# Attention scores and values of one Trainium2 kernel: row groups in turn, tile 1's rope summed on TensorE, and another order around the softmax

## The chip, the cores and the metric

The kernel runs on the 8 cores of one Trainium2 chip. Each core takes 8 of the 64 batch elements and works alone; no core talks to another. The metric is the device time of the slowest core in microseconds (us). The engines are TensorE (PE; PEld is its weight load), VectorE (DVE), ScalarE (ACT), GpSimd (POOL), and SyncE (SP), which only issues DMAs. They run side by side and wait for each other through semaphores.

## What is computed

```python
def cond(x, embedding, ...):               # per batch element a mix of 8 channel matrices
    att = softmax(mlp(embedding))
    out = einsum('boi,bih->boh', einsum('bk,koi->boi', att, weight), x) + (att @ bias_k)[:, :, None]
def attn(h):                               # h: (64, 32, 512); 32 heads of 16
    q = (h @ Wq).reshape(B, S, H, Dh)
    kv_latent = h @ Wc                     # 64 wide
    k = (kv_latent @ Wk).reshape(B, S, H, Dh)
    v = (kv_latent @ Wv).reshape(B, S, H, Dh)
    q = q * cos + rotate_half(q) * sin
    k = k * cos + rotate_half(k) * sin
    probs = softmax(einsum('bqhd,bkhd->bhqk', q, k) / sqrt(Dh))
    return einsum('bhqk,bkhd->bqhd', probs, v).reshape(B, S, H * Dh) @ Wo
x = x + attn(cond(x, ...))
x = x + ffn(conv1d(x, weight, groups=4) + context)   # ffn: x @ W.T + b and a gated mix of 4 low-rank terms
```

## The kernel before

A core holds its 8 batch elements of 32 tokens as two tiles (t = 0, 1) of 128 tokens; 4 batch elements stand in one tile, 32 rows each. Everything is written out by hand: each engine has its list of steps, in the order in which it does them, and waits on semaphores. PSUM has 8 banks, four named A, BB, CC, DD for each tile; the same bank serves many steps one after the other.

The steps that matter here, in PE's order:

- `latent(t)` gives kv_latent, transposed, twice one above the other (rows 0 to 63 and 64 to 127 hold the same 64 values) in `ps_lat(t)`. ACT's `latent_copy(t)` rounds all 128 rows into `lat_parts` and then copies the first 64 exactly into `lat`; DVE's `latent_low(t)` turns rows 64 to 127 of `lat_parts` into the rest that rounding left.
- `keys(t)`, `queries(...)` give k and q. The queries of tile 1 are made of three products of rounded parts, `queries_high`, `queries_rest` and `queries_low` (L325, L330, L335), which use `hid_hi`, `hid_lo`, `wq_hi` and `wq_lo`; ACT makes the `hi` parts, POOL the `lo` parts one after the other.
- `values(t)` (L355): 16 fp32 matmuls of 64 rows into 32 columns each, `lat` of one batch element against a quarter of `wv_sb`. The output partitions, and with them the array's column group, go round in fours. ACT's `value_copy(t)` takes the bank to `val`, from which SP's 4 DMAs for each tile spread it into `val_blk`.
- Rope on DVE, three operations for each of q and k and each tile: `rot` = times cos (L624), a second product with sin into a PSUM bank (L627), and their sum (L632). `turn` (L364) transposes the sum on PE by four 128x128 steps; ACT copies the result into `q_t`, or with four masks into the key blocks `k_blk`.
- `scores(t, half)` (L378): 16 fp32 matmuls of 64 rows into 32 columns. Half 0 reads rows 0 to 63 of `q_t` and `k_blk` (the heads that stand there), half 1 rows 64 to 127, so each half lies in one row group of 64 rows of the array; each writes a bank of its own. Within a half the column groups go round in fours.
- For each (t, half) DVE does `score_max` (L642) and `score_shift` (L646), ACT `prob_exp` (L813), PE `turn_prob` (L387), ACT `prob_copy` (L817) and PE `attend` (L400), which also reads `val_blk`. DVE's `attention_norm` follows.
- Then come the output projection, the residual, a step that turns 32-row pieces (L435, 16 fp32 matmuls over 4 row groups and 4 column groups), the convolution and the feed-forward part, none of which the change touches.

Of the kernel before, what the change touches and what calls it, by code (L numbers as in the profile page):

```python
# [10 lines left out]
P = 128  # L11
# [41 lines left out]
def build(nc, condition, mixing, x_tok, latent_w, wk, wq, wv, tables, wo, late, wf, wlora, out):  # L53
# [10 lines left out]
    with ctx:  # L64
# [25 lines left out]
        wq_sb, wk_sb = sb("wq_sb", [P, NP, F]), sb("wk_sb", [P, F])  # L90
        wv_sb = sb("wv_sb", [LAT, F])
        wk_hi, wk_lo = sb("wk_hi", [P, F], f32r), sb("wk_lo", [P, F], f32r)
# [21 lines left out]
        hid = sb("hid", [P, T, NP, P])  # L114
        q_rot, k_rot = sb("q_rot", [P, T, F]), sb("k_rot", [P, T, F])
        q_t = sb("q_t", [P, T, NC, P])
        k_blk = sb("k_blk", [P, T, HH, NC, P])
        lat = sb("lat", [LAT, T, P])
        lat_parts = sb("lat_parts", [P, T, P], f32r)
# [31 lines left out]
        def ps_k(t): return bank(t, DD)  # L151
        def ps_v(t): return bank(t, BB)
        def ps_tk(t): return bank(t, A)
# [71 lines left out]
        @block.sync  # L225
        def _(sp):

            sp.dma_start(condition_sb[:, :], condition).then_inc(condition_in, 16)
            sp.dma_start(mixing_sb[:, :], mixing).then_inc(mixing_in, 16)
            for t in range(T):  # L230
                sp.dma_start(x_in[:, t, :], x_tok[:, t, :]).then_inc(x_in_loaded[t], 16)
            sp.dma_start(latent_sb[:, :], latent_w).then_inc(latent_in, 16)
            sp.dma_start(wk_sb[:, :], wk).then_inc(wk_in, 16)
            sp.dma_start(wq_sb[:, 0:NP // 2, :], wq[:, 0:NP // 2, :]).then_inc(wq_in[0], 16)
            sp.dma_start(tables_sb[:, :], tables).then_inc(tables_in, 16)
            sp.dma_start(wv_sb[:, :], wv).then_inc(wv_in, 16)
            sp.dma_start(wq_sb[:, NP // 2:NP, :], wq[:, NP // 2:NP, :]).then_inc(wq_in[1], 16)
            for n in range(2):
                sp.dma_start(wo_raw[n], wo[:, NC // 2 * n:NC // 2 * (n + 1), :]).then_inc(wo_in[n], 16)
            sp.dma_start(late_sb[:, :], late).then_inc(late_in, 16)  # L240
            sp.dma_start(wf_raw[:, :, :], wf).then_inc(wf_in, 16)
            sp.dma_start(wlora_raw[:, :], wlora).then_inc(wlora_in, 16)

            for t in range(T):
                sp.wait_ge(val_ready, t + 1)
# [12 lines left out]
        def _(pe):  # L258
# [62 lines left out]
            def queries_high():  # L321
                pe.wait_ge(hid_hi_ready, 1)
                for q in range(NP):
                    pe.wait_ge(wq_hi_ready, q + 1)
# [21 lines left out]
            def values(t):  # L346

                if t == 0:
                    pe.wait_ge(wv_in, 16)
                pe.wait_ge(lat_ready, t + 1)  # L350
                pe.wait_ge(lat_lo_ready, t + 1)
                pe.wait_ge(bias_ready, t + 1)
                for b in range(NB):
                    for e in range(HH):
                        mm = pe.matmul(ps_v(t)[C * e:C * e + C, b * P:(b + 1) * P], lat[:, t, C * b:C * b + C],  # L355
                                       wv_sb[:, e * P:(e + 1) * P], start=True, stop=True)
                mm.then_inc(v_mm, 1)

            def turn(t, roped, rot, acc, turned):
# [6 lines left out]

            def scores(t, half):

                if half == 1:
                    pe.wait_ge(val_ready, t + 1)  # L370
                if half == 0:
                    pe.wait_ge(q_t_ready, t + 1)
                    pe.wait_ge(k_blk_ready, HH * (t + 1))
                rows = slice(HALF * half, HALF * half + HALF)
                for c in range(NC):
                    for b in range(NB):
                        tok = slice(C * b, C * b + C)
                        mm = pe.matmul(ps_scores(t, half)[tok, c * HH * C:(c + 1) * HH * C], q_t[rows, t, c, tok],  # L378
                                       k_blk[rows, t, :, c, tok], start=True, stop=True)
                mm.then_inc(s_mm, 1)  # L380

            def turn_prob(t, half):

                pe.wait_ge(p_exp, 2 * t + half + 1)
                for c in range(NC):
# [123 lines left out]
            turn(0, q_roped, q_rot, ps_tq(0), q_turned)  # L509
            queries_low()  # L510
            values(1)
            scores(0, 0)
            scores(0, 1)
            turn(1, q_roped, q_rot, ps_tq(1), q_turned)
            scores(1, 0)
            turn_prob(0, 0)
            scores(1, 1)
            attend(0, 0)
# [37 lines left out]
        def _(dve):  # L556
# [83 lines left out]
            def score_max(t, half):  # L640
                dve.wait_ge(s_mm, 2 * t + half + 1)
                dve.tensor_reduce(s_max[:, t, own(half)], score_rows(t, half), AX.X, ALU.max).then_inc(s_max_ready, 1)  # L642
# [99 lines left out]
            rope(0, q_parts, q_rot, ps_q_sin(0), q_roped)  # L742
            rope_parts(1, q_mm, ps_q(1), q_rot, ps_q_sin(1), q_parts)
            rope(1, q_parts, q_rot, ps_q_sin(1), q_roped)
            score_max(0, 0)
# [32 lines left out]
        def _(act):  # L778
# [3 lines left out]

            def latent_copy(t):
                act.wait_ge(lat_mm, t + 1)
                act.activation(lat_parts[:, t, :], ps_lat(t), ACT.Copy).then_inc(lat_hi_ready, 1)
                act.activation(lat[:, t, :], ps_lat(t)[0:LAT, :], ACT.Copy).then_inc(lat_ready, 1)

            def value_copy(t):
                act.wait_ge(v_mm, t + 1)
                if t == 0:  # L790
                    act.wait_ge(val_set, 1)
                act.activation(val[:, t, :, :].rearrange("p b (a d) -> p (b a) d", d=DV)[:, :, 0:D],
                               ps_v(t).rearrange("p (h d) -> p h d", d=D), ACT.Copy).then_inc(val_ready, 1)

# [81 lines left out]
            act.wait_ge(wk_in, 16)  # L876
            act.activation(wk_hi[:, :], wk_sb[:, :], ACT.Copy).then_inc(wk_hi_ready, 1)
            latent_copy(0)
            latent_copy(1)
            hidden_high()  # L880
            act.wait_ge(wq_in[0], 16)
# [11 lines left out]
            wo_high(2)  # L893
            wo_high(3)
            query_copy(1)
            prob_exp(0, 0)
            prob_copy(0, 0)
            prob_exp(0, 1)
# [179 lines left out]
```

## Time and profile before

| | us |
|---|---|
| three runs | 61.41, 62.3, 62.4; median 62.3 |
| the profiled execution | 60.63 |
| its span on the slowest core (core 1) | 58.8 |
| the other cores | 58.1 to 58.5 |
| busy: PE, PEld, DVE, ACT, POOL | 52.9, 40.9, 30.8, 29.0, 27.3 |

The span is the time from a core's first to its last instruction; 1.83 us of the profiled execution's time lie around it. A number such as 16.48 is a moment on core 1, in us from the span's start. A record is one PE instruction of the trace; an fp32 matmul leaves two, a matmul of rounded parts or a transpose one. The granted TensorE clock was 1.000 on all eight cores.

### The profile page before, as it was taken

The numbers are of one execution on the slowest core, as the hardware profiler recorded it, in microseconds if no ns is written. First come the engines' busy times: TensorE is split into PE (matmuls) and PEld (weight loads), VectorE is DVE, ScalarE is ACT, GpSimd is POOL, SyncE is SP. The second block draws the span as 40 slices with busy tenths as digits, with TensorE's granted clock in tenths as the row PEclk, the third lists the DMA queues.
The fourth block names the chain that finished last, engine by engine and source line by source line (L and its number), as shares of the span: only waits on it lengthen the run. The fifth ranks groups of instructions, "written<-read, shape, count | busy, mean of one in ns | idle before, by whom it ended". The sixth has DMA issues, their size and how long they took to land.

```text
span 58.8 us, 1558 instructions; the slowest of 8 cores (58.1 to 58.8 us)
## 1 busy us (share of the span) xinstructions
PE 52.9 (90%) x650; PEld 40.9 (70%) x650; DVE 30.8 (52%) x71; ACT 29.0 (49%) x64; POOL 27.3 (46%) x28
## 2 busy tenths in 40 slices
PE   4999958999999999995995999999999999999920
PEld 1335707997466667974773887785879999999900
DVE  2000478695996480899987438440613832452520
ACT  4503930455999997497247790940501405242000
POOL 6932019993599999439300008199400173500000
PEclk9999999999999999999999999999999999999999
DMA  0756799899989997202240000000000000000342
GB/s 0 209 85 190 273 201 237 214 307 373 384 212 274 314 261 141 73 11 52 59 85 0 11 0 0 6 11 0 0 0 0 0 11 0 0 0 0 116 152 89
DMA packets 3799, 6.39 MB, mean 109 GB/s; under 512 B 430, under 2 KB 2350, under 8 KB 3664
## 3 DMA queue, kind: packets, MB, share of 16 engines
q1 hardware_dynamic: 3504, 6.03, 37.6%
q10 hardware_dynamic: 288, 0.26, 1.3%
q8 instruction: 5, 0.08, 0.6%
q14 instruction: 2, 0.02, 0.2%
HBM read 5.21 MB, written 0.52 MB: 98 GB/s over the span
## 4 chain that ended last, share of the span: by engine, by line
PE 83%; DMA 5%; DVE 4%; ACT 3%; issue 1%; DVEq 0%
PE ps L447 9%; PE ps L378 6%; PE ps L317 6%; DMA condition_sb<-in_condition 5%; PE ps L400 4%; PE ps L387 4%; PE ps L364 4%; PE ps L426 4%; PE ps L415 4%; PE ps L292 3%; PE ps L464 3%; PE ps L355 3%; PE ps L311 3%; PE ps L473 3%; PE ps L468 3%; PE ps L421 3%
## 5 line engine op out<-in xcount | busy, mean ns | idle before, releaser
L942 POOL TENSOR_TENSOR wf_lo<-wf_raw,wf_hi 128x512 fp32r<-128x512 f32 x4 | 5.1, 1299 | 8.3 <-ACT wf_hi L868 8.3
L447 PE MATMUL ps<-late_sb,x_ph 128*128 128x128 f32 x48 | 5.8, 277 | 0.0
L447 PEld LDWEIGHTS ps<-late_sb,x_ph 128*128 128x128 f32 x48 | 5.5, 192 | 0.3 <-issue 0.2
L942 POOL TENSOR_TENSOR wq_lo<-wq_sb,wq_hi 128x512 fp32r<-128x512 f32 x4 | 5.0, 1270 | 1.7 <-ACT wq_hi L868 1.7
L951 POOL TENSOR_TENSOR conv_lo<-conv,conv_hi 128x512 fp32r<-128x512 f32 x2 | 2.5, 1270 | 6.5 <-ACT conv_hi L832 6.5
L262 PE MATMUL ps<-const-bfloat16-1.0 128*128 128x512 bf16 x10 | 4.2, 553 | 0.8 <-PEq L1070 0.8
L803 ACT ACTIVATE k_blk<-ps,mixing_sb 128x512 f32<-128x512 f32 x8 | 4.8, 684 | 0.0
L378 PE MATMUL ps<-k_blk,q_t 64*32 64x128 f32 x128 | 3.7, 271 | 0.7 <-ACT q_t L808 0.7
L317 PE MATMUL ps<-wq_sb,hid 128*128 128x512 f32 x8 | 3.8, 592 | 0.0
L378 PEld LDWEIGHTS ps<-k_blk,q_t 64*32 64x32 f32 x128 | 3.0, 106 | 1.1 <-ACT q_t L808 0.9
L967 POOL MEMSET val_blk<- 128x4352 f32 x1 | 3.7, 3720 | 0.0
L817 ACT ACTIVATE prob_t<-ps 128x512 f32<-128x512 f32 x4 | 2.3, 596 | 2.6 <-PE ps L387 2.6
L946 POOL TENSOR_TENSOR wo_lo<-wo_tail,wo_hi 128x512 fp32r<-128x512 f32 x2 | 2.5, 1274 | 1.8 <-ACT wo_hi L872 1.8
L292 PE MATMUL ps<-mix_blk,x_in 128*128 128x128 f32 x16 | 2.4, 281 | 0.9 <-DVE mix_blk L591 0.9
L400 PE MATMUL ps<-val_blk,prob_t 128*32 128x68 f32 x128 | 2.5, 223 | 0.7 <-ACT prob_t L817 0.7
L832 ACT ACTIVATE conv_hi<-conv 128x512 fp32r<-128x512 f32 x2 | 1.3, 631 | 3.8 <-DVE conv L678 3.8
L292 PEld LDWEIGHTS ps<-mix_blk,x_in 128*128 128x128 f32 x16 | 2.0, 191 | 1.4 <-DVE mix_blk L591 1.4
L624 DVE TENSOR_TENSOR q_rot<-ps,tables_sb 128x512 f32<-128x512 f32 x2 | 1.4, 692 | 3.0 <-PE ps L335 1.7
L713 DVE TENSOR_TENSOR q_rot<-ps,k_rot 128x256 f32<-128x256 f32 x4 | 1.6, 421 | 2.6 <-PE ps L486 2.6
L400 PEld LDWEIGHTS ps<-val_blk,prob_t 128*32 128x32 f32 x128 | 2.0, 108 | 1.3 <-ACT prob_t L817 1.1
L642 DVE TENSOR_REDUCE s_max<-ps 128x16 f32<-128x512 f32 x4 | 2.7, 686 | 0.3 <-PE ps L378 0.2
L646 DVE TENSOR_TENSOR prob<-ps,s_max 128x512 f32<-128x512 f32 x4 | 2.8, 691 | 0.1
(125 smaller groups left out, 125.7 us busy)
## 6 DMA issues: line engine op xcount, KB each, us to landing
wq_sb<-in_wq SPq DMA_DIRECT2D x2, 512.0 KB, 9.1
wf_raw<-in_wf SPq DMA_DIRECT2D x1, 1024.0 KB, 15.0
val_blk<-val SPq DMA_DIRECT2D x8, 68.0 KB, 4.1
x_in<-in_x_tok SPq DMA_DIRECT2D x2, 256.0 KB, 6.9
conv<-in_wo SPq DMA_DIRECT2D x1, 512.0 KB, 10.2
wo_tail<-in_wo SPq DMA_DIRECT2D x1, 512.0 KB, 12.4
late_sb<-in_late SPq DMA_DIRECT2D x1, 264.0 KB, 12.5
latent_sb<-in_latent_w SPq DMA_DIRECT2D x1, 256.0 KB, 7.1
```

The source lines that it names most:

```text
L262: pe.matmul(acc, busy[:, 0:P], busy, start=True, stop=True)
L292: mm = pe.matmul(ps_hid(t)[:, q * P:(q + 1) * P], x_in[:, t, q * M:(q + 1) * M], mix_blk[:, t, :, :].rearrange("r b o -> r (b o)"), start= ...
L317: mm = pe.matmul(ps_q(0), hid[:, 0, q, :], wq_sb[:, q, :], start=(q == 0), stop=(q == NP - 1))
L378: mm = pe.matmul(ps_scores(t, half)[tok, c * HH * C:(c + 1) * HH * C], q_t[rows, t, c, tok], k_blk[rows, t, :, c, tok], start=True, stop=True)
L400: mm = pe.matmul(ps_att(t, half)[tok, c * HH * DV:(c + 1) * HH * DV], prob_t[:, t, half, c, tok], val_blk[:, t, b, :, quad * DV:(quad + 1) ...
L447: mm = pe.matmul(ps_y(t)[:, b * P:(b + 1) * P], x1_ph[:, t, b, d:d + M], wconv[:, d, :], start=(d == 0), stop=(d == 2))
L642: dve.tensor_reduce(s_max[:, t, own(half)], score_rows(t, half), AX.X, ALU.max).then_inc(s_max_ready, 1)
L646: dve.tensor_tensor(prob[:, t, own(half), :], score_rows(t, half), s_max[:, t, own(half)].unsqueeze(2).to_broadcast([P, SLOTS, C]), ALU.su ...
L803: act.activation(k_blk[:, t, e, :, :].rearrange("p c n -> p (c n)"), ps_tk(t), ACT.Copy, scale=mixing_part("quarter")[:, e:e + 1]).then_in ...
L942: pool.tensor_tensor(lo[:, n, :], raw[:, n, :], hi[:, n, :].bitcast(f32), ALU.subtract).then_inc(lo_ready, 1)
L946: pool.tensor_tensor(wo_lo[:, c, :], wo_raw[c // 2][:, c % 2, :], wo_hi[:, c, :].bitcast(f32), ALU.subtract)\
L967: pool.memset(val_blk[:, :, :, :, :], 0.0).then_inc(blocks_cleared, 1)
```

## The change

Six edits, all between the latent step and the softmax:

- Values: `lat` gets all 128 rows, `wv_sb` is loaded twice, one copy above the other, and the 16 matmuls alternate between rows 0 to 63 (batch elements 0 and 1) and rows 64 to 127 (2 and 3), which write two banks. ACT copies them in two operations. The banks are others than before, so a few waits are new: `queries_high` on the value copy of tile 0, `values(1)` on the key blocks of tile 0, `turn_prob(0, 0)` on the value copy of tile 1.
- Scores: the two halves of a tile are one block of 32 matmuls that alternate between the halves; one semaphore count at its end instead of two.
- Rope of q of tile 1: DVE writes the second product to `q_sin` in SBUF and no longer adds; PE turns both products and accumulates them in PSUM (`turn_sum`).
- PE's order: `scores(0)` ahead of `values(1)`; both halves of `scores(1)` ahead of `turn_prob(0, 0)`.
- ACT's order: both `lat_parts` and `hidden_high` ahead of both copies to `lat`; `wo_high(3)` behind `prob_exp(0, 0)`.
- Loads: wv is 256 KB instead of 128.

```diff
-        wv_sb = sb("wv_sb", [LAT, F])
+        wv_sb = sb("wv_sb", [P, F])
...
-        q_rot, k_rot = sb("q_rot", [P, T, F]), sb("k_rot", [P, T, F])
+        q_rot, k_rot, q_sin = sb("q_rot", [P, T, F]), sb("k_rot", [P, T, F]), sb("q_sin", [P, F])
...
-        def ps_v(t): return bank(t, BB)
+        VALUE_BANKS = ((BB, NB + CC), (A, NB + BB))
+        def ps_v(t, group): return ps[:, VALUE_BANKS[t][group], 0:NB // 2 * P]
...
             def queries_high():
                 pe.wait_ge(hid_hi_ready, 1)
+                pe.wait_ge(val_ready, 2)
...
             def values(t):
-
                 if t == 0:
                     pe.wait_ge(wv_in, 16)
+                if t == 1:
+                    pe.wait_ge(k_blk_ready, HH)
                 pe.wait_ge(lat_ready, t + 1)
-                pe.wait_ge(lat_lo_ready, t + 1)
                 pe.wait_ge(bias_ready, t + 1)
-                for b in range(NB):
+                for n in range(NB // 2):
                     for e in range(HH):
-                        mm = pe.matmul(ps_v(t)[C * e:C * e + C, b * P:(b + 1) * P], lat[:, t, C * b:C * b + C],
-                                       wv_sb[:, e * P:(e + 1) * P], start=True, stop=True)
+                        for g in range(2):
+                            rows, b = slice(LAT * g, LAT * g + LAT), NB // 2 * g + n
+                            mm = pe.matmul(ps_v(t, g)[C * e:C * e + C, n * P:(n + 1) * P], lat[rows, t, C * b:C * b + C],
+                                           wv_sb[rows, e * P:(e + 1) * P], start=True, stop=True)
                 mm.then_inc(v_mm, 1)
+
+            def turn_sum(t, parts, rot, part_sin, acc, turned):
+
+                pe.wait_ge(parts, t + 1)
+                for c in range(NC):
+                    cols = slice(c * P, (c + 1) * P)
+                    pe.matmul(acc[:, cols], rot[:, t, cols], table("ident"), start=True, stop=False, is_transpose=True)
+                    mm = pe.matmul(acc[:, cols], part_sin[:, cols], table("ident"), start=False, stop=True, is_transpose=True)
+                mm.then_inc(turned, 1)
...
-            def scores(t, half):
-
-                if half == 1:
-                    pe.wait_ge(val_ready, t + 1)
-                if half == 0:
-                    pe.wait_ge(q_t_ready, t + 1)
-                    pe.wait_ge(k_blk_ready, HH * (t + 1))
-                rows = slice(HALF * half, HALF * half + HALF)
+            def scores(t):
+
+                pe.wait_ge(val_ready, 2 * (t + 1))
+                pe.wait_ge(q_t_ready, t + 1)
+                pe.wait_ge(k_blk_ready, HH * (t + 1))
                 for c in range(NC):
                     for b in range(NB):
                         tok = slice(C * b, C * b + C)
-                        mm = pe.matmul(ps_scores(t, half)[tok, c * HH * C:(c + 1) * HH * C], q_t[rows, t, c, tok],
-                                       k_blk[rows, t, :, c, tok], start=True, stop=True)
+                        for half in range(2):
+                            rows = slice(HALF * half, HALF * half + HALF)
+                            mm = pe.matmul(ps_scores(t, half)[tok, c * HH * C:(c + 1) * HH * C], q_t[rows, t, c, tok],
+                                           k_blk[rows, t, :, c, tok], start=True, stop=True)
                 mm.then_inc(s_mm, 1)
...
             def score_max(t, half):
-                dve.wait_ge(s_mm, 2 * t + half + 1)
+                dve.wait_ge(s_mm, t + 1)
...
-            rope_parts(1, q_mm, ps_q(1), q_rot, ps_q_sin(1), q_parts)
-            rope(1, q_parts, q_rot, ps_q_sin(1), q_roped)
+            rope_parts(1, q_mm, ps_q(1), q_rot, q_sin, q_parts)
...
             def latent_copy(t):
-                act.wait_ge(lat_mm, t + 1)
-                act.activation(lat_parts[:, t, :], ps_lat(t), ACT.Copy).then_inc(lat_hi_ready, 1)
-                act.activation(lat[:, t, :], ps_lat(t)[0:LAT, :], ACT.Copy).then_inc(lat_ready, 1)
+                act.wait_ge(lat_lo_ready, t + 1)
+                act.activation(lat[:, t, :], ps_lat(t), ACT.Copy).then_inc(lat_ready, 1)
...
-                act.activation(val[:, t, :, :].rearrange("p b (a d) -> p (b a) d", d=DV)[:, :, 0:D],
-                               ps_v(t).rearrange("p (h d) -> p h d", d=D), ACT.Copy).then_inc(val_ready, 1)
+                for g in range(2):
+                    batches = slice(NB // 2 * g, NB // 2 * (g + 1))
+                    act.activation(val[:, t, batches, :].rearrange("p b (a d) -> p (b a) d", d=DV)[:, :, 0:D],
+                                   ps_v(t, g).rearrange("p (h d) -> p h d", d=D), ACT.Copy).then_inc(val_ready, 1)
...
             wo_high(2)
-            wo_high(3)
             query_copy(1)
             prob_exp(0, 0)
+            wo_high(3)
```

The order of PE's matmuls from the last part of the queries of tile 1 to the first attend, before (L355 values, L378 scores, L364 the turn of q, L387 the turns of the probabilities, L400 attend; x counts matmuls):

```order
L335 MATMUL ps<-wq_hi,conv_lo 128x512 x4
L355 MATMUL ps<-wv_sb,lat 32x128 x16
L378 MATMUL ps<-k_blk,q_t 32x128 x32
L364 MATMUL ps<-tables_sb,q_rot 128x128 x4
L378 MATMUL ps<-k_blk,q_t 32x128 x16
L387 MATMUL ps<-tables_sb,prob 128x128 x4
L378 MATMUL ps<-k_blk,q_t 32x128 x16
L400 MATMUL ps<-val_blk,prob_t 32x68 x16
```

PE's same stretch in the changed kernel, from the scores of tile 0 on (L390 scores, L359 values, L368 and L369 the two products of q turned, L401 the turn of the probabilities):

```order
L390 MATMUL ps<-k_blk,q_t 32x128 x32
L359 MATMUL ps<-wv_sb,lat 32x128 x16
L368 MATMUL ps<-tables_sb,q_rot 128x128
L369 MATMUL ps<-tables_sb,q_sin 128x128
L368 MATMUL ps<-tables_sb,q_rot 128x128
L369 MATMUL ps<-tables_sb,q_sin 128x128
L368 MATMUL ps<-tables_sb,q_rot 128x128
L369 MATMUL ps<-tables_sb,q_sin 128x128
L368 MATMUL ps<-tables_sb,q_rot 128x128
L369 MATMUL ps<-tables_sb,q_sin 128x128
L390 MATMUL ps<-k_blk,q_t 32x128 x32
L401 MATMUL ps<-tables_sb,prob 128x128 x4
```

Values of tile 1 moved behind the scores of tile 0, the turn of q has eight matmuls instead of four, and no scores are left behind the turn of the first probabilities.

ACT around the softmax, before (k_blk the last key block, val the values, wo_hi the rounded output weights, q_t the turned queries, prob and prob_t the probabilities):

```order
L808 ACTIVATE q_t<-ps 128x512 [waits q_turned]
L803 ACTIVATE k_blk<-ps,mixing_sb 128x512 [waits k_turned]
L792 ACTIVATE val<-ps 128x32x16 [waits v_mm]
L872 ACTIVATE wo_hi<-wo_tail 128x512 [waits wo_in_1] x2
L808 ACTIVATE q_t<-ps 128x512 [waits q_turned]
L813 ACTIVATE prob<-prob 128x512 [waits s_shifted]
L817 ACTIVATE prob_t<-ps 128x512 [waits p_turned]
```

ACT at the same place in the changed kernel:

```order
L824 ACTIVATE q_t<-ps 128x512 [waits q_turned]
L819 ACTIVATE k_blk<-ps,mixing_sb 128x512 [waits k_turned]
L808 ACTIVATE val<-ps 128x16x16 [waits v_mm]
L808 ACTIVATE val<-ps 128x16x16
L888 ACTIVATE wo_hi<-wo_tail 128x512 [waits wo_in_1]
L824 ACTIVATE q_t<-ps 128x512 [waits q_turned]
L829 ACTIVATE prob<-prob 128x512 [waits s_shifted]
L888 ACTIVATE wo_hi<-wo_tail 128x512 [waits wo_in_1]
L833 ACTIVATE prob_t<-ps 128x512 [waits p_turned]
```

The values take two operations, and one of the two wo_hi moved from ahead of the second q_t to behind the first exponential.

## Rows read from the trace of the kernel before

**Rows 1.** Page, part 4: chain that ended last, share by engine.
```profile
PE 83%; DMA 5%; DVE 4%; ACT 3%; issue 1%; DVEq 0%
```

**Rows 2.** Busy time by stretch: us, PE PEld DVE ACT POOL, PEclk, DMA share, GB/s.
```profile
33.90:56.30 22.40, 22.29 (x276) 19.70 (x274) 9.66 (x27) 7.61 (x20) 7.62 (x6) 1.00 0.05 17
```

**Rows 3.** Timeline of PE: start us, us, engine, line, op, idle before.
```profile
16.48 1.08 PE L355 MATMUL ps<-wv_sb,lat 64*32 64x128 f32 x32
...
22.07 0.63 PE L364 MATMUL ps<-tables_sb,q_rot 128*128 128x128 f32 x4
22.45 1.18 PE L335 MATMUL ps<-wq_hi,conv_lo 128*128 128x512 f32 x4
23.56 1.08 PE L355 MATMUL ps<-wv_sb,lat 64*32 64x128 f32 x32
24.46 1.54 PE L378 MATMUL ps<-k_blk,q_t 64*32 64x128 f32 x64
25.93 0.66 PE L364 MATMUL ps<-tables_sb,q_rot 128*128 128x128 f32 x4
27.27 1.08 PE L378 MATMUL ps<-k_blk,q_t 64*32 64x128 f32 x32 [0.69 <-ACT q_t L808]
28.28 0.66 PE L387 MATMUL ps<-tables_sb,prob 128*128 128x128 f32 x4
28.87 1.08 PE L378 MATMUL ps<-k_blk,q_t 64*32 64x128 f32 x32
29.88 0.68 PE L400 MATMUL ps<-val_blk,prob_t 128*32 128x68 f32 x32
...
31.83 0.68 PE L400 MATMUL ps<-val_blk,prob_t 128*32 128x68 f32 x32 [0.69 <-ACT prob_t L817]
```

**Rows 4.** PE records alive in a stretch (x): L378 twice, then L435.
```profile
24.46:24.90 0.44, 0.44 (x17) 1.00 0.11 32
24.90:25.34 0.44, 0.44 (x40) 1.00 0.02 5
...
40.39:40.64 0.25, 0.24 (x32) 1.00 0.00 0
```

**Rows 5.** Timeline of ACT.
```profile
13.85 0.28 ACT L785 ACTIVATE lat_parts<-ps 128x128 fp32r<-128x128 f32 x1 [0.62 <-PE ps L311]
...
17.82 0.58 ACT L792 ACTIVATE val<-ps 128x512 f32<-128x512 f32 x1
18.30 4.11 ACT L803 ACTIVATE k_blk<-ps,mixing_sb 128x512 f32<-128x512 f32 x7
...
25.20 1.14 ACT L872 ACTIVATE wo_hi<-wo_tail 128x512 fp32r<-128x512 f32 x2
...
28.98 0.60 ACT L817 ACTIVATE prob_t<-ps 128x512 f32<-128x512 f32 x1 [1.24 <-PE ps L387]
...
41.09 0.39 ACT L828 ACTIVATE x_ph<-ps 128x256 f32<-128x256 f32 x1 [2.15 <-PE ps L435]
```

**Rows 6.** Timeline of DVE.
```profile
24.28 0.69 DVE L627 TENSOR_TENSOR ps<-ps,tables_sb 128x512 f32<-128x512 f32 x1
...
25.61 0.68 DVE L642 TENSOR_REDUCE s_max<-ps 128x16 f32<-128x512 f32 x1
```

**Rows 7.** Timeline of POOL.
```profile
20.34 1.29 POOL L971 TENSOR_TENSOR conv_lo<-hid,conv_hi 128x512 fp32r<-128x512 f32 x1
```

**Rows 8.** Timeline of SP's queue: DMA issues.
```profile
5.89 0.57 SPq L239 DMA_DIRECT2D conv<-in_wo  x1
...
18.42 10.88 SPq L250 DMA_DIRECT2D val_blk<-val  x8
```

**Rows 9.** Page, part 6: DMA issues, KB each, median us to landing.
```profile
val_blk<-val SPq DMA_DIRECT2D x8, 68.0 KB, 4.1
...
conv<-in_wo SPq DMA_DIRECT2D x1, 512.0 KB, 10.2
wo_tail<-in_wo SPq DMA_DIRECT2D x1, 512.0 KB, 12.4
```

More of the change, by code:

```diff
@@ L114, in build @@
         hid = sb("hid", [P, T, NP, P])
-        q_rot, k_rot = sb("q_rot", [P, T, F]), sb("k_rot", [P, T, F])
+        q_rot, k_rot, q_sin = sb("q_rot", [P, T, F]), sb("k_rot", [P, T, F]), sb("q_sin", [P, F])
         q_t = sb("q_t", [P, T, NC, P])
         k_blk = sb("k_blk", [P, T, HH, NC, P])
-        lat = sb("lat", [LAT, T, P])
+        lat = sb("lat", [P, T, P])
         lat_parts = sb("lat_parts", [P, T, P], f32r)
@@ L244, in _ @@
             for t in range(T):
-                sp.wait_ge(val_ready, t + 1)
+                sp.wait_ge(val_ready, 2 * (t + 1))
                 if t == 0:
@@ L377, in scores @@
                         tok = slice(C * b, C * b + C)
-                        mm = pe.matmul(ps_scores(t, half)[tok, c * HH * C:(c + 1) * HH * C], q_t[rows, t, c, tok],
-                                       k_blk[rows, t, :, c, tok], start=True, stop=True)
+                        for half in range(2):
+                            rows = slice(HALF * half, HALF * half + HALF)
+                            mm = pe.matmul(ps_scores(t, half)[tok, c * HH * C:(c + 1) * HH * C], q_t[rows, t, c, tok],
+                                           k_blk[rows, t, :, c, tok], start=True, stop=True)
                 mm.then_inc(s_mm, 1)
             def turn_prob(t, half):
+                if t == 0 and half == 0:
+                    pe.wait_ge(val_ready, 2 * T)
                 pe.wait_ge(p_exp, 2 * t + half + 1)
@@ L510, in _ @@
             queries_low()
+            scores(0)
             values(1)
[L512 to L515, printed above, removed]
+            turn_sum(1, q_parts, q_rot, q_sin, ps_tq(1), q_turned)
+            scores(1)
             turn_prob(0, 0)
-            scores(1, 1)
             attend(0, 0)
@@ L781, in mix_bias_copy, with latent_high, latent_copy @@
                 act.activation(mix_bias[:, t, :], ps_bias(t), ACT.Copy).then_inc(bias_ready, 1)
-            def latent_copy(t):
+            def latent_high(t):
                 act.wait_ge(lat_mm, t + 1)
                 act.activation(lat_parts[:, t, :], ps_lat(t), ACT.Copy).then_inc(lat_hi_ready, 1)
-                act.activation(lat[:, t, :], ps_lat(t)[0:LAT, :], ACT.Copy).then_inc(lat_ready, 1)
+            def latent_copy(t):
+                act.wait_ge(lat_lo_ready, t + 1)
+                act.activation(lat[:, t, :], ps_lat(t), ACT.Copy).then_inc(lat_ready, 1)
             def value_copy(t):
@@ L877, in _ @@
             act.activation(wk_hi[:, :], wk_sb[:, :], ACT.Copy).then_inc(wk_hi_ready, 1)
+            latent_high(0)
+            latent_high(1)
+            hidden_high()
             latent_copy(0)
             latent_copy(1)
-            hidden_high()
             act.wait_ge(wq_in[0], 16)
@@ L1051 @@
         "wq": phase_rows(a["L0_attn_Wq"]),
-        "wk": np.concatenate(2 * [a["L0_attn_Wk"]]), "wv": by_place(a["L0_attn_Wv"]),
+        "wk": np.concatenate(2 * [a["L0_attn_Wk"]]), "wv": np.concatenate(2 * [by_place(a["L0_attn_Wv"])]),
         "wo": by_phase(a["L0_attn_Wo"]).reshape(NC, P, F).transpose(1, 0, 2),
```

## Prediction

> **What bounds the kernel now.** I read the chain of work that ended last first: 83% of the span is TensorE (PE) [rows 1]. Then the busy time by stage: from 33.90 us on PE is busy 22.29 of 22.40 us, and its clock is granted in full [rows 2]. So whatever is gained before 33.9 us reaches the end, as long as what PE needs there comes earlier as well. Third, PE's own timeline of the attention [rows 3]: it is dense up to the turn of q of tile 1, waits 0.69 us for ScalarE's (ACT) q_t of tile 1 and again 0.69 us for ACT's prob_t, and is dense otherwise. The change has two sources of gain: fewer PE microseconds where PE is dense, and an earlier end of those waits. All moments below are core 1's, in us from the span's start.
>
> **What a product pair costs.** One fp32 matmul leaves two records. The 16 score matmuls of a half are 32 records; they start at 27.27 and the next kind of work at 28.28, so they hold PE 1.01 [rows 3]. Within one row group four column groups turn: 16 or 17 records in 0.44, 27 ns each [rows 4]; 32 of them are 0.87, and the remaining 0.14 is the change to the next kind. When both halves stand behind each other (64 records, 24.46 to 25.93) they take 1.47, not 1.88 [rows 3]: in the middle 0.44 us 40 records run instead of 17 [rows 4], so the second row group is already working beside the first. L435, which uses 4 row groups and 4 column groups, puts 32 records into 0.25 [rows 4]. So I price two alternating row groups at half of 27 ns: 64 score records are 0.87 + 0.14 = 1.01 and 32 value records 0.44 + 0.14 = 0.58. If alternating did nothing the prices were 1.47 to 1.88 and 1.01; those are the other bounds.
>
> In L435's row 32 records start within 0.25 us, under 8 ns apart. The Trainium skill, "TensorE: Matmul & The Clock Gate", section "Wait — 56ns, not 53.3ns?", says that starts of matmuls never lie closer than about 25 ns, however small they are. By it the alternation would bring nothing, and the time is that of rival A below; this trace disagrees, and I go by the row.
>
> **The change part by part.**
> - Values of tile 0: 1.01 becomes 0.58, PE is dense around it, and what follows needs DVE and ACT results that are ready or move along: (DVE's rope of q of tile 0 follows the queries at once), everything up to q of tile 1 comes 0.43 earlier. The turn of q of tile 0 goes from 22.07 to 21.64, the low part of the queries from 22.45 to 22.02, its end from 23.56 to 23.13 [rows 3].
> - Cover of that step: the low part needs hid_lo, which POOL finishes at 20.34 + 1.29 = 21.63 [rows 7]. ACT now does both copies to lat behind hidden_high, no longer the first of them in an idle gap: one small copy more in its dense stretch, 0.28 as a record, less the 0.1 by which ACT overlaps neighbours (17.82 + 0.58 against the next start at 18.30) [rows 5]. I take 0.17: hid_lo at 21.80, 0.22 before PE asks. With 0.28 it is still 0.11.
> - ACT's value copy is two of 256 columns instead of one of 512. A 256-column copy lasts 0.39 [rows 5]; with the same overlap two cost 0.56 against 0.48, 0.08 more; bounds 0 and 0.3. The seven key blocks that ended at 22.41 end at 22.41 + 0.17 + 0.08 = 22.66 [rows 5]. q_t of tile 0 waited for the turn's end (22.70 [rows 3]); the turn now ends at 22.27 and ACT is what is late: q_t runs from 22.55 to 23.15, and the scores of tile 0 start at 23.18, PE being free at 23.13.
> - Scores of tile 0 stand at 23.18 instead of 24.46, ahead of values(1) (whose banks and columns they do not share). No kind of array use changes between the two (values to scores took 23.56 to 24.46, 0.90 [rows 3]): values(1) starts at 24.08 and PE is free at 24.66. Values(1) also waits for the four key blocks of tile 0, done by about 21, which costs nothing.
> - Rope of q of tile 1: DVE's third operation, which stood between the end of the second product at 24.97 and the first maximum at 25.61 [rows 6], is gone, and four more turns of PE replace it. DVE's second product started at 24.28 and starts 0.43 earlier, at 23.85, ending at 24.54 [rows 6], before PE's 24.66. Four turns hold PE 0.59 (28.28 to 28.87 [rows 3]), 0.14 of it the change: 0.11 each. Eight end at 24.66 + 0.66 + 0.44 = 25.76, where four ended at 25.93 + 0.66 = 26.59 [rows 3]. No row shows an accumulating turn: 0 extra below, and above that each waits for the one before (rival B). I take 0.11, since four accumulating matmuls of 512 columns into one bank start within 22.45 to 23.56 without such gaps [rows 3].
> - ACT ahead of q_t(1): values(1) end at 24.08 + 0.65 = 24.73; two copies and one wo_hi follow (the two wo_hi took 1.14, so 0.52 apart [rows 5]): 24.78 + 0.56 + 0.52 = 25.86. The other wo_hi stands behind the first exponential. Before, q_t(1) waited for the turn's end at 26.59; now it starts at 25.86, and the scores of tile 1 at 26.51, not at 27.27 [rows 3]: 0.76 earlier. DVE's maximum of (0, 0) now waits for both halves, at about 24.4, and still starts over 1 us ahead of its 25.61 [rows 6]; it is off the path.
> - Scores of tile 1 are 1.01 in one piece; before, the second half stood behind the turn of the first probabilities and held back attend(0,0) until 29.88, though prob_t was there at 28.98 + 0.60 = 29.58 [rows 5], ACT having taken it 0.70 after the turn's start at 28.28. Now the turn starts at 26.51 + 1.01 = 27.52, and attend(0,0) at 27.52 + 0.70 + 0.60 + 0.04 = 28.86: 1.02 earlier. What is late next is ACT's copy: PE idles about 0.9 us there, a new wait.
> - Behind it the order is the old one: exp(0,1), one ACT operation of such a size behind the copy, is done at about 29.3 for a turn at 28.86 + 0.61 = 29.47. DVE gets s_mm at about 27.6, does four operations of 0.7 and ends the last shift at 30.4, in time for the exponentials of tile 1, which ACT reaches at about 30.65. attend(0,1) goes from 31.83 to 30.81 [rows 3], and 1.02 is carried on.
> - Loads: wv is 128 KB larger. It is issued ahead of wo, whose first half lands at 5.89 + 10.2 = 16.1 and whose second, issued at about 6.5, at 18.9 [rows 8, 9]: 512 KB in 2.8, so 128 KB are 0.7. ACT takes the first half after 17.82 - 1.14 = 16.7, now after 16.85, so 16.8 is just hidden; up to 0.1 of it may not be. Spreading the values starts at 18.42 and all eight are issued by 29.30 [rows 8], with 4.1 to landing in the median [rows 9]; the last issues of tile 1 landed faster than that and attend(1,0) asks at about 33. Val is ready within 0.3 of before, so nothing changes there.
>
> Sum: 1.0 us off a profiled execution of 60.63 us (span 58.8 and 1.83 around it) gives 59.6. That execution lies 1.7 below the median of the three runs, 62.3; the same 1.0 off the median gives **61.3**.
>
> **The rivals.**
> - A, alternating brings nothing since records cannot start closer than about 25 ns. For it: the 27 ns of one row group are near that. Against it: 40 records in 0.44 and 32 in 0.25 [rows 4]. Values(0) gain nothing; scores of tile 0 run 23.56 to 25.19 (64 x 25 ns), values(1) to 26.13, the eight turns to 27.23, q_t(1) to 27.86, scores of tile 1 from 27.90 to 29.64, and attend(0,0) starts at 30.98 instead of 29.88: 1.1 slower, 63.4. It decides from about 20 ns per record on, where the gain is gone.
> - B, the accumulating turns run one by one, each 0.33 less some overlap (0.66 less three times 0.11), say 0.3: 24.66 + 2.4 = 27.1. Scores of tile 1 start at 27.8, the turn of the first probabilities at 28.8, attend(0,0) at 30.1 against 29.88: no gain, 62.5. Nothing speaks for it but that no row shows it.
> - C, ACT is later than I sum up (both value copies at 0.39 without overlap, lat at 0.28, the loads 0.1 late): 0.1 + 0.1 + 0.2 = 0.4 more ahead of the two q_t. It leaves 0.6: 61.7, and counts as my forecast's own range.
> - D, ACT costs nothing extra (two value copies as long as one, the lat copies in gaps), so that both q_t start where PE's turns end: scores of tile 0 at 23.13, 0.05 earlier than in my sum, the eight turns end at 25.71, q_t(1) starts at 25.74, 0.12 earlier than in my sum. The gain is 1.14, 61.15.
>
> **How the numbers follow.** Forecast with C: 0.60. D, or a forecast that the spread of runs pushes beyond: 0.20. B or another full loss: 0.12. A: 0.08. The three runs of before lie 1.0 apart (61.41 to 62.4), so half a microsecond is added at each end: from 61.15 less 0.5, rounded out by what the forecast's own 0.3 could add, to B: 60.3 to 62.5. Two per cent, about what a measurement of this kernel can tell from no change, is 1.25 us, just above my 1.0: faster 0.32 (D's share and half of what lies near the bound), within 0.60, slower 0.08 (A, whose 63.4 is just at the bound, and what could add to it).
>
> **What would show it.** Values: 32 records within 0.65 instead of 1.08. Scores: one block of 64 in 1.1 for each tile; if A, 1.6 or more. Eight turns in 1.1; if B, 2. q_t of both tiles starts with no idle time ahead of it on ACT; scores of tile 1 at about 26.5; PE idle about 0.9 for prob_t of (0, 0); the stage from attend(1,0) on as long as before. I am wrong if hid_lo ends a wait of PE, or if the idle time ahead of attend(0,0) and (0,1) eats more than the shorter blocks give.

## Result and profile after

| | before | changed |
|---|---|---|
| median of 20 runs, us | 62.48 | 61.52 |
| lowest, us | 61.16 | 61.01 |
| profiled execution and its span, us | 60.63, 58.8 | 61.01, 59.2 |
| spans of the other cores, us | 58.1 to 58.5 | 57.5 to 58.8 |

The compared runs give a ratio, changed to before, of 1.0071 (95% interval 1.0039 to 1.0103).

The ratio says 0.7% slower: no gain. The medians fell by 0.96 us. The two do not contradict each other, as the ratio leaves out slow runs: it sets the few fastest runs of the kernel before (3 of its 20 took under 62 us) against 17 of the 20 of the changed one, so it does not compare runs of one kind, as shown below. I had forecast 61.3 and a gain of 1.0.

In the profiled executions, 60.63 and 61.01, no core starts as late as is usual in the other runs. The changed kernel loses 0.4 there, and it is from their traces that the cause is read.

The page of the changed kernel, for its slowest core, core 7 (busy time, then the chain by engine):

```profile
span 59.2 us, 1567 instructions; the slowest of 8 cores (57.5 to 59.2 us)
...
PE 51.0 (86%) x654; PEld 39.5 (67%) x654; DVE 30.3 (51%) x70; ACT 29.2 (49%) x66; POOL 27.3 (46%) x28
...
PE 83%; issue 5%; DVE 4%; ACT 3%; DVEq 0%
```

PE is 1.9 us less busy than before, and the span is 0.4 longer. Its timeline on that core, with the columns of [rows 3] (start, length, engine, line, operation, tiles, shapes, count; in brackets the idle time ahead and what ended it):

```profile
16.01 0.67 PE L359 MATMUL ps<-wv_sb,lat 64*32 64x128 f32 x32
...
19.90 1.17 PE L327 MATMUL ps<-wq_hi,conv_hi 128*128 128x512 f32 x4 [0.48 <-issue]
...
22.18 1.17 PE L337 MATMUL ps<-wq_hi,conv_lo 128*128 128x512 f32 x4
24.44 1.13 PE L390 MATMUL ps<-k_blk,q_t 64*32 64x128 f32 x63 [1.09 <-issue]
...
27.84 1.15 PE L390 MATMUL ps<-k_blk,q_t 64*32 64x128 f32 x64 [0.80 <-issue]
...
30.26 0.68 PE L414 MATMUL ps<-val_blk,prob_t 128*32 128x68 f32 x32 [0.69 <-ACT prob_t L833]
...
32.22 0.68 PE L414 MATMUL ps<-val_blk,prob_t 128*32 128x68 f32 x32 [0.69 <-ACT prob_t L833]
```

The blocks are as short as forecast (values 16.01 to 16.61, 0.60; scores 0.88 in records), but the scores of tile 0 stand 1.09 us still. The same view of the best core, core 1:

```profile
16.00 0.67 PE L359 MATMUL ps<-wv_sb,lat 64*32 64x128 f32 x32
...
21.57 1.19 PE L337 MATMUL ps<-wq_hi,conv_lo 128*128 128x512 f32 x4
22.77 1.13 PE L390 MATMUL ps<-k_blk,q_t 64*32 64x128 f32 x63
23.65 0.27 PE L359 MATMUL ps<-wv_sb,lat 64*32 64x128 f32 x1
...
23.68 0.68 PE L359 MATMUL ps<-wv_sb,lat 64*32 64x128 f32 x31
24.29 0.33 PE L368 MATMUL ps<-tables_sb,q_rot 128*128 128x128 f32 x1
...
25.11 0.27 PE L369 MATMUL ps<-tables_sb,q_sin 128*128 128x128 f32 x1
26.17 1.15 PE L390 MATMUL ps<-k_blk,q_t 64*32 64x128 f32 x64 [0.79 <-issue]
27.25 0.66 PE L401 MATMUL ps<-tables_sb,prob 128*128 128x128 f32 x4
28.59 0.68 PE L414 MATMUL ps<-val_blk,prob_t 128*32 128x68 f32 x32 [0.69 <-ACT prob_t L833]
...
30.55 0.68 PE L414 MATMUL ps<-val_blk,prob_t 128*32 128x68 f32 x32 [0.69 <-ACT prob_t L833]
```

Here scores of tile 0 start 6.77 us behind the values of tile 0, on core 7 8.43 us, in the kernel before 7.98 [rows 3]. What released them is ACT. Its timeline on core 7 (against [rows 5]):

```profile
14.38 1.16 ACT L884 ACTIVATE wq_hi<-wq_sb 128x512 fp32r<-128x512 f32 x2
16.41 1.15 ACT L884 ACTIVATE wq_hi<-wq_sb 128x512 fp32r<-128x512 f32 x2 [0.86 <-DMA wq_sb<-in_wq]
18.11 1.15 ACT L888 ACTIVATE wo_hi<-conv 128x512 fp32r<-128x512 f32 x2 [0.56 <-DMA conv<-in_wo]
19.17 0.64 ACT L808 ACTIVATE val<-ps 128x256 f32<-128x256 f32 x2
19.70 4.16 ACT L819 ACTIVATE k_blk<-ps,mixing_sb 128x512 f32<-128x512 f32 x7
23.69 0.65 ACT L824 ACTIVATE q_t<-ps 128x512 f32<-128x512 f32 x1
```

On core 7 ACT waits 0.86 us for wq's second half and 0.56 for wo; the value copy, the seven key blocks and q_t stand behind these two in its queue, so q_t ends at 24.34 and the scores start at 24.44. The same delay makes `queries_high` wait 0.48 at 19.90 for the value copy, the wait that the change added. It costs nothing more: PE stands still for ACT again in front of the scores. ACT's timeline on core 1:

```profile
16.44 1.15 ACT L888 ACTIVATE wo_hi<-conv 128x512 fp32r<-128x512 f32 x2
17.48 0.66 ACT L808 ACTIVATE val<-ps 128x256 f32<-128x256 f32 x2
18.01 4.18 ACT L819 ACTIVATE k_blk<-ps,mixing_sb 128x512 f32<-128x512 f32 x7
22.00 0.68 ACT L824 ACTIVATE q_t<-ps 128x512 f32<-128x512 f32 x1
...
24.41 0.66 ACT L808 ACTIVATE val<-ps 128x256 f32<-128x256 f32 x2 [1.16 <-PE ps L359]
24.95 0.63 ACT L888 ACTIVATE wo_hi<-wo_tail 128x512 fp32r<-128x512 f32 x1
25.48 0.60 ACT L824 ACTIVATE q_t<-ps 128x512 f32<-128x512 f32 x1
```

Here both loads were in time, and q_t ends at 22.68, 1.66 earlier. In the kernel before, core 7 also waits for wo; ACT's timeline there:

```profile
17.57 1.15 ACT L872 ACTIVATE wo_hi<-conv 128x512 fp32r<-128x512 f32 x2 [0.96 <-DMA conv<-in_wo]
```

and PE's on the same core:

```profile
16.23 1.08 PE L355 MATMUL ps<-wv_sb,lat 64*32 64x128 f32 x32
...
24.20 1.05 PE L378 MATMUL ps<-k_blk,q_t 64*32 64x128 f32 x44
```

0.96 us of waiting, and the scores still start 7.97 behind the values. The slack is to be seen on core 1 of the kernel before, where the load was in time (ACT's timeline):

```profile
22.73 0.60 ACT L808 ACTIVATE q_t<-ps 128x512 f32<-128x512 f32 x1 [0.33 <-PE ps L364]
```

ACT stands idle 0.33 ahead of q_t of tile 0, and q_t ends at 23.33, 1.13 before the scores of tile 0 start at 24.46 [rows 3]; values(1) alone hold PE 0.90 of that. Together 1.46.

A measure that leaves out how early a core began: from the start of the values of tile 0 to the start of PE's last matmul (before, core 1: 16.48 to 55.91). I call it the tail.

| kernel | tail on its 8 cores, us |
|---|---|
| before | 39.39 to 39.45 |
| changed | 38.59, 38.65, 38.69 (wo in time), 38.85, 39.59, 39.70, 39.77, 40.28 (core 7) |

So the change is worth 0.8 us where the loads are in time, and costs up to 0.9 where they are not.

### The profile page after: what moved, and what is told of

It reads as the page before. It is cut to its first block, busy times and chain, and to the rows that moved or that the text cites. A ratio compares the mean times of both kernels' runs of the same rounds, so it can differ in the third digit from the quotient of the medians.

```text
span 59.2 us, 1567 instructions; the slowest of 8 cores (57.5 to 59.2 us)
## 1 busy us (share of the span) xinstructions
PE 51.0 (86%) x654; PEld 39.5 (67%) x654; DVE 30.3 (51%) x70; ACT 29.2 (49%) x66; POOL 27.3 (46%) x28
## 4 chain that ended last, share of the span: by engine, by line
PE 83%; issue 5%; DVE 4%; ACT 3%; DVEq 0%
PE ps L461 9%; PE ps L318 6%; PE ps L263 5%; PE ps L414 4%; PE ps L390 4%; PE ps L401 4%; PE ps L429 3%; PE ps L440 3%; PE ps L293 3%; PE ps L478 3%; PE ps L312 3%; PE ps L487 3%; PE ps L482 3%; PE ps L435 3%; PE ps L469 3%
## 5 line engine op out<-in xcount | busy, mean ns | idle before, releaser
L390 PE MATMUL ps<-k_blk,q_t 64*32 64x128 f32 x128 | 2.3, 273 | 1.9 <-issue 1.9
L390 PEld LDWEIGHTS ps<-k_blk,q_t 64*32 64x32 f32 x128 | 1.8, 105 | 2.5 <-issue 2.5
```

## Experiments

**The load's size, alone and taken back (e1, e2).**

```diff
-        wv_sb = sb("wv_sb", [LAT, F])
+        wv_sb = sb("wv_sb", [P, F])
...
-        "wv": by_place(a["L0_attn_Wv"]),
+        "wv": np.concatenate(2 * [by_place(a["L0_attn_Wv"])]),
```

> The kernel before with one thing added: wv is loaded twice, 256 KB instead of 128, and the second copy is not used. Theory L (the larger load pushes back the second half of wq and wo, ACT stands at its copy of wo, and the value copy, key blocks and q_t behind it are late): on some cores ACT waits 0.2 to 1 us for wq or wo ahead of the value copy; spans of those cores grow by what exceeds the slack that q_t had, 0.3 to 0.8 us, the time of the whole by 0.3 to 0.8 over the kernel before. Theory N (such late landings come from run to run whatever wv's size, and the profile of before was one without them): same time as the kernel before, within 0.3 us.

62.54, the kernel before beside it 62.54. Nothing lost, which theory L did not expect, yet ACT does wait for wo on four of eight cores, on core 5 longest (ACT's timeline of e1, core 5):

```profile
17.72 1.15 ACT L872 ACTIVATE wo_hi<-conv 128x512 fp32r<-128x512 f32 x2 [1.46 <-DMA conv<-in_wo]
```

PE's timeline on that core:

```profile
15.86 1.08 PE L355 MATMUL ps<-wv_sb,lat 64*32 64x128 f32 x32
...
23.95 1.24 PE L378 MATMUL ps<-k_blk,q_t 64*32 64x128 f32 x52
```

1.46 of waiting move the scores from 7.98 to 8.09 behind the values: the kernel before swallows nearly all of it. e2 takes the extra half of the load back out of the changed kernel (wv_sb is 64 rows again); the second row group multiplies by rows of wk, so half of the values are not the reference's:

```diff
-                                           wv_sb[rows, e * P:(e + 1) * P], start=True, stop=True)
+                                           (wv_sb, wk_sb)[g][rows, e * P:(e + 1) * P], start=True, stop=True)
```

> The changed kernel with wv loaded once (128 KB); the second row group of the values multiplies by rows of wk instead, which lie in SBUF already, so half of the values are not the reference's. Every instruction of the engines is as in the changed kernel. Theory L: no or short waits of ACT for wq and wo, all cores at about 57.5 to 58, the whole 0.7 to 1 us faster than the changed kernel's 61.5. Theory N: as the changed kernel, 61.5, with cores up to 59.7.

61.47, the time that theory N had, though with as few waits as theory L had. In its profiled run only core 5 waited for wo by over 0.2 us, but for 1.72 (ACT's timeline of e2, core 5):

```profile
18.62 1.15 ACT L888 ACTIVATE wo_hi<-conv 128x512 fp32r<-128x512 f32 x2 [1.72 <-DMA conv<-in_wo]
```

Its tail is 40.47 and its span 59.7. Core 0 also has a span of 59.7, with a tail of 38.64 and no such wait, and core 2 has 59.5 with 38.65: these two were late before the values began. That was new, and neither theory had it.

**ACT's copies of wo out of the way (e3 on the changed kernel, e4 on the one before).**

```diff
-            wo_high(0)
-            wo_high(1)
             value_copy(0)
...
             key_blocks(1, range(3, HH))
+            wo_high(0)
+            wo_high(1)
```

> The changed kernel with ACT's first two copies of wo moved from ahead of the value copy of tile 0 to behind the last key block, where ACT stands idle 1.1 us. Both L and N say that a late wo then delays nothing on the path: no wait of ACT for wo ahead of the key blocks, q_t of tile 0 starts at the end of PE's turn, spans at most 58, the whole 60.2 to 60.7. A theory that the alternation or the accumulating turns cost something of their own would leave it at 61.5. A late second half of wq is still in the way and may leave 0.2 to 0.4 on a core.

Tail 38.49 to 38.54 on all eight cores, spans 57.3 to 58.5, 60.3 in the profiled execution. The late loads no longer cost anything, and a theory that alternation or turns cost something falls. But the other three runs took 61.4 to 61.9, which I had not expected, each with one or two cores at 59.5 to 60.1.

> The kernel before with the same move of ACT's first two copies of wo. Theory L: with the small wv wo was no hindrance, so it gives nothing, within 0.3 us of the kernel before. Theory N: it takes the late landings out of the kernel before too; its median comes down from about 62.4 to 61.3, the level of its best runs.

62.36, no gain (0.18 under the kernel before): a late wo is not what makes the usual time of the kernel before. Its tails are 39.41 to 39.47, as in the kernel before, where core 7 had 39.42 though it waited 0.96.

**What makes the late cores.** In e1's profiled run core 4 has a span of 60.7 and a tail of 39.40. PE's timeline at the start of core 4:

```profile
8.75 1.49 PE L262 MATMUL ps<-const-bfloat16-1.0 128*128 128x512 bf16 x3
10.03 1.06 PE L292 MATMUL ps<-mix_blk,x_in 128*128 128x128 f32 x4
...
11.31 1.66 PE L292 MATMUL ps<-mix_blk,x_in 128*128 128x128 f32 x8
```

and of core 0, whose span is 58.3:

```profile
8.54 0.71 PE L292 MATMUL ps<-mix_blk,x_in 128*128 128x128 f32 x4 [0.94 <-DVE mix_blk L591]
...
9.59 1.06 PE L292 MATMUL ps<-mix_blk,x_in 128*128 128x128 f32 x8
```

Eight records of the channel mix take 1.66 instead of 1.06 us. Core 4's matmuls run at half pace until about 12.6 us, core 0's no longer at 8.5. The recorded granted clock reads 1.00 in these microseconds on both cores, so the pace has to be read from the records. This is over before the change begins and costs such a core about 2.1 us. Most runs of the kernel before have one core or more at 60.2 to 61.1 beside others at about 58.4. The profiled runs of e1 and e4 have one (core 4 at 60.7, core 2 at 60.2), so there it, not wo, sets the time (62.51 and 62.03). Such a core comes to its loads late: the late cores of e2 wait for none and have the full 0.8 of the change. That it also sets the usual 61.5 of the changed kernel is likely, not shown: e3, which no late wo can delay, has the same spans, but core 5 of e2 reached 59.7 by a late wo.

**The same ACT delay in both kernels (e5, e9).** Two copies of wk into an unused tile:

```diff
+            for n in range(2):
+                act.activation(delay[:, n, :], wk_sb[:, :], ACT.Copy)
             wo_high(0)
             wo_high(1)
```

> The kernel before with two extra ACT copies of 128x512 (0.52 us apart, 1.04 together, results unused) right ahead of its first copy of wo. Theory S (the kernel before has slack of about 1.4 us between the end of ACT's key blocks and the scores of tile 0, which the change has used up): scores of tile 0 start no more than 0.1 later, counted from the values of tile 0 (7.97 us), and the last residual likewise: nothing lost. Rival (a late ACT costs both kernels the same): 1.0 lost.

ACT's timeline of e5 on core 2:

```profile
16.32 1.14 ACT L887 ACTIVATE delay<-wk_sb 128x512 f32<-128x512 f32 x2
17.38 1.13 ACT L873 ACTIVATE wo_hi<-conv 128x512 fp32r<-128x512 f32 x2
```

PE's:

```profile
16.04 1.08 PE L356 MATMUL ps<-wv_sb,lat 64*32 64x128 f32 x32
...
24.02 1.21 PE L379 MATMUL ps<-k_blk,q_t 64*32 64x128 f32 x52
```

The scores start 7.98 behind the values as before, though the copies of wo stand 1.06 later than their place. The tail is 39.43 on this core, 39.40 to 39.47 on seven cores and 39.66 on core 0, which waited 0.49 for wo on top of the delay. So 1.06 of delay are free in the kernel before, and 1.5 are nearly so, as the slack of 1.46 says. (The one run took 61.12.)

A first form for the changed kernel (e6), with the copies in fp32, has no result, as they did not fit into the memory; e9 writes them as bf16.

> The changed kernel with two extra ACT copies of 128x512 (about 1.04 us together, results unused, written as bf16 since the memory is full) ahead of its first copy of wo, as in e5 on the kernel before. Theory S (the change has used up the slack between ACT's key blocks and the scores of tile 0): from the values of tile 0 to the scores of tile 0 7.8 us instead of 6.8, and 1.0 more to the last residual (38.5 instead of 37.5), level with or behind the kernel before (38.2). Rival (slack elsewhere takes it up, and the late copies of wo in the changed kernel's profile stand beside something else): less than 0.3 lost.

ACT's timeline of e9 on core 1:

```profile
16.64 1.15 ACT L905 ACTIVATE delay<-wk_sb 128x512 bf16<-128x512 f32 x2
17.68 1.15 ACT L889 ACTIVATE wo_hi<-conv 128x512 fp32r<-128x512 f32 x2
```

PE's:

```profile
16.18 0.67 PE L360 MATMUL ps<-wv_sb,lat 64*32 64x128 f32 x32
...
24.01 1.13 PE L391 MATMUL ps<-k_blk,q_t 64*32 64x128 f32 x63 [1.07 <-issue]
```

The scores start 7.83 behind the values instead of 6.77; the tail is 39.68 here and 39.67 to 39.80 on all cores, 1.1 above the cores in time of the changed kernel. 1.04 of delay cost 1.06 (and the one run took 62.41). So the change removed the slack in front of the scores of tile 0.

**The rope sum back on DVE (e8).**

```diff
-            turn_sum(1, q_parts, q_rot, q_sin, ps_tq(1), q_turned)
+            turn(1, q_roped, q_rot, ps_tq(1), q_turned)
...
+            rope(1, q_parts, q_rot, ps_q_sin(1), q_roped)
```

> The changed kernel with tile 1's rope sum back on DVE and four turns on PE instead of eight. By my sum: PE's turn then waits for DVE's third operation (0.65 us more) but is 0.44 shorter, so the turn ends about 0.15 us later than with the eight; q_t of tile 1 was held by ACT's copies until 0.1 after the turn's end, so the whole loses 0.1 to 0.2 us on a core whose loads were in time. If accumulating turns cost more than 0.11 each, it loses nothing or gains.

Tails of 38.70 to 38.75 on five cores whose loads were in time, against 38.59 to 38.69: 0.1 lost, as expected (the one run took 61.84, with late cores). An accumulating turn costs 0.11 like any other (core 1 above: eight starts from 24.29 to 25.11).

**An evenly started array (e7, e10, e11).**

```diff
-                keep_clock(bank(0, A), 6)
+                keep_clock(bank(0, A), 7)
...
+                keep_clock(bank(0, A), 1)
                 pe.wait_ge(mid2_rows_ready, 1)
...
-            keep_clock(bank(0, A), 3)
+            keep_clock(bank(0, A), 5)
```

> The changed kernel with the late copies of wo as in the earlier run, and four more of the idle 128x512 bf16 matmuls that keep TensorE busy at the start (7, 1, 1 and 5 of them instead of 6, 1 and 3). If the cores at 59.6 to 60.0 of the earlier runs are those on which TensorE's matmuls still run at half pace at 4 to 10 us, and the denser start makes it rise early on all cores, no core is above 58.9 and the time is 60.3 to 60.6 in nearly all runs. If the denser start does nothing to it, one core or two of eight still stand at 59.7 and the median stays at 61.6; the added matmuls may cost such cores up to 1 us more.

61.06 (60.59 to 62.44): better than e3's 61.59, measured on another chip, but above my 60.3 to 60.6. Cores at 58.8 to 59.3 remain, and in one of the four runs two at 60.4 and 60.6.

> The kernel before with four more idle 128x512 bf16 matmuls at the start (7, 1, 1 and 5). If the half pace of some cores at 4 to 10 us is what makes its usual 62.4, most runs come to 61.0 to 61.4. If not, 62.4 stays.

61.73 in five runs: 0.5 under the kernel before beside it (62.19), above my 61.4. One of the five took 63.22, with core 2 at 61.4: a late core can also become later.

> The changed kernel with the same denser start. Beside e10 this compares both kernels on evenly started cores. Theory S: the loads of wo, late by 0.2 to 1.7 us on some cores, are hidden in the kernel before and not in the changed one, which takes 61.0 or a little more: no better than the kernel before, while its best cores stand at 57.3 to 57.6 against 58.1. Rival (a late wo plays no part, the change gains its 0.8 on all cores): 60.3 to 60.5.

60.79, nine of ten runs between 60.5 and 61.02 (the tenth took 66.56). My expectation of 61.0, level with e10, was wrong by sign: the changed kernel is 0.94 faster than e10. The reason is in the spans: a core that starts late still sets the time (59.8 to 60.1 in four runs of e10, 58.7 to 59.2 in nine of e11), now by about 1.3 us instead of 2.1, and in e11's profiled run three cores that wait for wo (tails 39.32 to 39.50) started up to 1.6 earlier and stay below it. Theory S names what a late wo costs a core, not always what the run shows.

**Values of tile 1 first (e12), and all together (e13).**

```diff
-            scores(0)
             values(1)
+            scores(0)
```

> The changed kernel with values(1) ahead of scores(0) again, as in the kernel before; the rest as changed. PE does the same work, but it no longer stands right behind q_t of tile 0: the 0.58 of values(1) fills the time in which ACT finishes q_t, so 0.5 of ACT's delay by late loads is hidden, and ACT gets values(1) sooner. I expect 37.4 from the values of tile 0 to the last residual where loads were in time (37.5 in the changed kernel), and 0.5 us less than the changed kernel on cores whose wo is over 0.5 late. Rival (the order of these two is worth the 1.28 us by which it starts the scores earlier): it loses 0.5.

38.47 to 38.48 on four cores: 0.12 better where loads were in time. Core 4 waited 1.40 for wo and has 39.66, 1.18 lost. Its copies of wo start 1.52 later behind the values than those of core 0 of this run (1.97 against 0.45), so about 0.35 is hidden, less than the 0.5 that I expected. On core 7 of the changed kernel they start 1.66 later than on core 1, and 1.69 are lost. The median of ten runs is 61.35.

> The changed kernel with ACT's first two copies of wo behind the last key block, values(1) ahead of scores(0), and the denser start (7, 1, 1, 5 idle matmuls). From the values of tile 0 to the last residual 37.2 to 37.35 us on every core, whatever the landing of wo; cores at 57.2 to 58.9; time 60.0 to 60.6, 0.3 to 0.6 below the changed kernel with the denser start alone (60.8). If values(1) first and the late wo do not add, it is 37.36 and 60.3 to 60.6.

Tails 38.43 to 38.48 on all cores, 60.74 in 12 runs beside 62.55 of the kernel before: ratio 0.9829, interval 0.9668 to 0.999. Its median is below both kernels', but above my 60.0 to 60.6 and only 0.05 below e11's, measured on another chip. Cores that start late, at 58.6 to 59.3 in most runs and at 60.3 and 60.5 in two (62.07, 62.24), still set the time.

**Is it wv's 128 KB that make wo late? (e14)** The edits of e2 and of the denser start together.

> The changed kernel with the denser start and wv loaded once (the second row group of the values multiplies by rows of wk, so half of the values are not the reference's); beside e11, which is the same with the 256 KB wv and took 60.8. Theory L (the larger wv makes wo late): at most one core of eight waits for wo, and the time is 60.3 or less. Theory N (late anyway): three or four cores wait, up to 1.7 us, 60.8.

61.06, so nothing gained against e11. One core shows a wait for wo of over 0.15 us (0.43). Counting the cores on which ACT waits that long for wo or wq in the profiled runs without an added delay or a moved wo: with 256 KB 4, 4, 2, 3 and 4 of eight (changed, e1, e8, e11, e12), with 128 KB 1, 1, 1 and 1 (before, e2, e10, e14). The first half of wo lands on average at 16.8 to 17.1 us in the first five and at 16.3 to 16.7 in the other four. So the larger load makes late cores more frequent and wo about 0.45 us later, but waits of 1.72 (e2) and 1.41 (e10) happened without it.

## Why the prediction was wrong

- **Prices of the blocks**: right. Scores of tile 1 hold PE 26.17 to 27.25, 1.08 (forecast 1.01), values 0.60 (0.58), eight turns in 1.09 (1.10). The rows of the two halves overlapping in the old trace [rows 4] had told the price. Rival A is out: 63 records of the scores start within 0.88 us, 14 ns each. By the Trainium skill, "TensorE: Matmul & The Clock Gate", section "Wait — 56ns, not 53.3ns?", none would start closer than about 25 ns; the trace disagrees. Rival B is out by the turns' starts.
- **The way to attend on a core whose loads were in time**: right in kind, 0.2 too good. Counted from the values of tile 0 the scores of tile 0 start at 6.77 (forecast 6.70), q_t(1) at 9.48 (9.38), the scores of tile 1 at 10.17 (10.03), attend(0,0) at 12.59 (12.38). The terms undersized are the handing over of q_t from ACT to PE (0.09 instead of 0.03 and 0.05) and the change to and from a block (1.08 instead of 1.01). Gain 0.8 instead of 1.02. The new wait of PE for prob_t was forecast, at 0.9; it is 0.69.
- **The step on the loads ("16.8 is just hidden; up to 0.1 of it may not be")**: this failed, and it is why the profiled execution lost time. I worked out wo's landing on the one core of the page and put at most 0.1 us of it on the path, in rival C too. Measured, wo landed between 16.3 and 18.0 on the eight cores, and ACT waited 0.56 for it and 0.86 for wq on core 7, 0.76 to 0.96 for wo on three more. I had also noted that q_t would now be what the scores wait for, and did not join the two: everything ahead of q_t in ACT's queue then costs one for one. The kernel before hides about 1.4 us there (e5, e1 core 5), because ACT stood idle 0.33 ahead of q_t and the low part of the queries and values(1) stood between q_t and the scores; the changed kernel hides nothing (e9). Core 7 of the old profile showed 0.96 us of waiting for wo, and I had not looked at ACT on the other seven cores.
- **Cover for queries_high's new wait**: not named. It was a wait of 0.48 on core 7, in the shadow of the wait for q_t behind it.
- **hid_lo and the value copy**: right; neither ended a wait of PE on core 1.
- **The number**: 61.3 against a median of 61.52, and a gain in the medians of 0.96 against 1.0, but for a reason that the prediction did not have, so this is in part luck. I carried the gain of an execution without a late core over to the median, as if both were set by the same thing. The usual run is slower because a core starts at half pace; such a core waits for no load and gets the 0.8. In the profiled execution, which has no core so late, a core with late loads sets the time, and there I was wrong by the sign: 0.4 lost. The ratio follows from both: its few runs of the kernel before took 61.2 to 62.0, while 16 of the 17 of the changed kernel have a slowest core at 59.4 to 60.1, as e3 has without any late wo. That most of these are set by a late start, and so are not of the kind that they are compared with, is argued from the spans alone; only profiled runs show what a core waited for. How the changed kernel compares with the one before where no core starts late rests on one profiled execution of each.

## What to carry over

Before you pull a step forward to the moment its input is ready, list what stands ahead of that input in its engine's queue, and look for waits on DMAs there on every core, not on the page's core alone: slack that looked like waste may be hiding them. On an 8-core kernel compare the distance between two fixed points on each core; it separated 0.1 us here, where the time of a run did not separate 1. And before you trust a ratio, ask whether the runs on its two sides were held up by the same thing. A copy of a weight that is needed 17 us later does not belong ahead of one on the path.

## What the runs showed of the hardware

- Matmuls in two row groups and four column groups run side by side: 64 fp32 records start in 0.88 us against 1.27 for two halves in a row. In one row group four records, one for each column group, start 6 to 7 ns apart and the next four 109 ns after them (kernel before, from 24.46); with two row groups a round of eight takes the same 109 ns (changed kernel, core 1, from 22.77). So the 27 ns of [rows 4] is a mean, not a distance between starts.
- A matmul in the other row group can start while earlier ones of the first still do (core 1: one value record at 23.65, at the same time as the last score record).
- Some cores run their first matmuls at half pace up to 9 to 13 us (changed kernel core 0, e1 core 4, e10 core 2), others only up to 4 to 6 (e1 core 0, kernel before core 1); the recorded granted clock is 1.00 on both. Four more idle matmuls shortened what it usually costs the slowest core from about 2.1 to about 1.3 us (e10, e11), and did not remove it: single runs still had cores at 60.3 to 61.4 (e7, e10, e13).
- The same 512 KB load takes from 9.6 to 12.2 us from issue to landing on different cores of one run (first half of wo, e2).
